# VectorE takes a finished block's statistics, expert choice and slots behind the step's shift, low part and maximum

### What is the reference?

```python
# x: (1, 4096, 256) float32; E = 8 experts, H = 512, top 2 of 8
def attn(z):                       # one head, causal
    Q, K, V = z @ Wq.T, z @ Wk.T, z @ Wv.T
    s = where(causal, Q @ K.T / sqrt(256), -inf)
    return softmax(s) @ V @ Wo.T
def ffn(z):                        # mixture of experts
    p = softmax(z @ Wg)            # 8 logits of each token
    keep the two largest p, scaled to sum 1, as scores
    return sum over the two experts e of
           score[e] * (relu(z @ W1[e] + b1[e]) @ W2[e] + b2[e])
x = x + attn(layernorm(x))         # layernorm: (x - mean) / sqrt(var + 1e-5)
x = x + ffn(layernorm(x))
```

### Which lines change?

In VectorE's list the statistics of the new rows are cut off from `attention_out` and made a function of their own, `x1_statistics`. In the step it is called behind `shift` and `p_low`, ahead of `running_max`. `choose` and `slots` are called behind `running_max` and no longer at the head of the step. No instruction is added or removed, and the other engines' lists stay as they are.

```diff
                 ins.then_inc(logit_ready, 1)
+
+            def x1_statistics(b):
                 for k in range(2):
                     dve.wait_ge(x1_done, 2 * b + k + 1)
                     V.bn_stats(stat2[:, k], x1[:, k]).then_inc(x1_stats1, 1)
@@
                 for p in at_step(T_STEP, s):
                     xt_low(p, ps_x)
-                for b in at_step(L_STEP, s):
-                    choose(b)
-                    if b == NP2 - 1:
-                        w2_low(0)
-                for b in at_step(R_STEP, s):
-                    slots(b)
                 for b in range(NP2):
                     if s == last(b) + 1:
                         max_of_queries(b)
@@
                 u = unit_ahead(s, LOW_AHEAD)
                 if u is not None:
                     p_low(u)
+                for b in at_step(OUT_STEP, s):
+                    x1_statistics(b)
                 if s < NU:
                     running_max(s)
+                for b in at_step(L_STEP, s):
+                    choose(b)
+                    if b == NP2 - 1:
+                        w2_low(0)
+                for b in at_step(R_STEP, s):
+                    slots(b)
                 for p in at_step(T_STEP, s):
                     if p + 2 < NP2:
                         x_statistics(p + 2)
```

### Where does the old version spend its time?

One profiled execution on the slowest core, in us unless ns is written; L12 is line 12 of the kernel. 1 busy time (PEld: TensorE's weight loads), 2 busy tenths in 40 slices (PEclk: granted clock), 3 DMA queues, 4 the chain that ended last, 5 costly groups with the idle time before them and its releaser, 6 DMA issues.

```text
span 811.5 us, 18238 instructions
## 1 busy us (share of the span) xinstructions
PE 735.4 (91%) x5523; PEld 698.1 (86%) x5524; DVE 566.3 (70%) x1403; ACT 416.5 (51%) x837; POOL 300.5 (37%) x446
## 2 busy tenths in 40 slices
PE   6888898998999999999999997808999999999995
PEld 5888898998999999999999996707988998899994
DVE  3687777876768686767676888657666666666663
ACT  3656556664556575656565775632343434433342
POOL 6125564343235050414050503131444444444444
PEclk9999999998999999999999998958999999999998
DMA  6001221111111010000010431672444444444443
GB/s 214 34 28 53 66 80 63 37 60 40 40 40 41 15 53 27 28 27 27 18 38 1 157 105 56 204 262 47 80 79 72 74 75 78 77 70 75 77 74 40
DMA packets 46113, 55.43 MB, mean 68 GB/s; under 512 B 4832, under 2 KB 41440, under 8 KB 45792
## 3 DMA queue, kind: packets, MB, share of 16 engines
q1 hardware_dynamic: 31088, 34.63, 14.2%
q0 software_dynamic: 13568, 18.90, 12.9%
q10 hardware_dynamic: 1392, 1.07, 0.4%
HBM read 30.43 MB, written 24.15 MB: 67 GB/s over the span
## 4 chain that ended last, share of the span: by engine, by line
PE 76%; DVE 11%; issue 3%; ACT 3%; DMA 2%; POOL 2%; ACTq 1%; DVEq 0%; POOLq 0%; SPq 0%
PE ps L424 46%; PE ps L512 8%; PE ps L516 7%; PE ps L514 7%; PE ps L626 4%; PE ps L602 2%; DVE ring_lo L844 2%; DVE x L931 2%; DVE stat L940 1%; DVE pair_max L888 1%; DMA w_lo<-in_L_ffn_W 1%; POOL xg_rows L1268 1%; DVE ring L914 1%; DMA wg_sb<-in_L_ffn_Wg 1%; DVE w_lo L844 1%
## 5 line engine op out<-in xcount | busy, mean ns | idle before, releaser
L512 PE MATMUL ps<-v_hi,p_hi 128*128 128x266 f32 x528 | 159.3, 302 | 19.2 <-DVE ring_lo L844 18.7
L1292 POOL DMA_INDIRECT out<-y_sb,xf x71 | 110.5, 1557 | 157.0 <-ACT y_sb L815 124.4
L424 PE MATMUL ps<-q_hi,xt_hi 128*128 128x256 f32 (+1 forms) x544 | 155.0, 285 | 0.1
L424 PE MATMUL ps<-q_lo,xt_hi 128*128 128x256 f32 (+1 forms) x544 | 153.6, 282 | 0.0
L424 PE MATMUL ps<-q_hi,xt_lo 128*128 128x256 f32 (+1 forms) x544 | 153.4, 282 | 0.0
L516 PE MATMUL ps<-v_hi,ring_lo 128*128 128x266 f32 x528 | 152.8, 289 | 0.0
L514 PE MATMUL ps<-v_lo,p_hi 128*128 128x264 f32 x528 | 152.4, 289 | 0.0
L512 PEld LDWEIGHTS ps<-v_hi,p_hi 128*128 128x128 f32 x528 | 101.5, 192 | 24.8 <-issue 17.8
L691 ACT COPY ring<-ps 128x512 f32<-128x512 f32 (+1 forms) x136 | 77.9, 573 | 68.5 <-PE ps L424 68.5
L424 PEld LDWEIGHTS ps<-q_hi,xt_hi 128*128 128x128 f32 x544 | 103.8, 191 | 0.3 <-ACT ring L691 0.3
L424 PEld LDWEIGHTS ps<-q_lo,xt_hi 128*128 128x128 f32 x544 | 103.9, 191 | 0.0
(11 more groups left out here) (187 smaller groups left out, 1687.6 us busy)
## 6 DMA issues: line engine op xcount, KB each, us to landing
xf<-xg_rows SPq DMA_DIRECT2D x71, 130.0 KB, 2.3
w_lo<-in_L_ffn_W SPq DMA_DIRECT2D x16, 512.0 KB, 3.8
x_res<-in_L_attn_in_features SPq DMA_DIRECT2D x16, 256.0 KB, 2.9
out<-x SPq DMA_DIRECT2D x16, 256.0 KB, 2.2
ring<-in_L_attn_in_features SPq DMA_DIRECT2D x8, 256.0 KB, 2.8
b_sb<-in_L_ffn_b SPq DMA_DIRECT2D x1, 2048.0 KB, 7.2
x_early<-in_L_attn_in_features SPq DMA_DIRECT2D x6, 256.0 KB, 6.6
out<-y_sb,xf POOLq DMA_INDIRECT x71, 3.8
```

The source lines that it names most:

```text
L424: ins = nc.tensor.matmul(dst, a, b, start=start and k == 0, stop=stop and k == n - 1, skip_group_check=not check)
L512: nc.tensor.matmul(ps_o[:, j], hi, v_hi[:, kt], start=i == 0 and n == 0, stop=False, skip_group_check=True)
L1292: G.indirect_dma_start(out=out, out_offset=bass.IndirectOffsetOnAxis(ap=xf[:, u, C_TOK:C_TOK + 1].bitcast(U32), axis=0), in_=y_sb[:, u], i ...
```

### What were the times without the change?

| what | value |
|---|---|
| time of the kernel before, median of 3 runs | 809.68 us (808.25 to 811.67) |
| the profiled execution's own time | 813.24 us |
| its span in the trace | 811.5 us |
| PE (matmuls) busy | 735.4 us, 91% |
| DVE (VectorE) busy | 566.3 us, 70% |
| ACT (ScalarE) busy | 416.5 us, 51% |
| POOL (GpSimd) busy | 300.5 us, 37% |
| mean granted TensorE clock | 0.969 of full speed |
| chain that ended last: PE, DVE, issue, ACT | 76%, 11%, 3%, 3% of the span |

### What was predicted before the run?

The prediction took TensorE to bound attention, with VectorE reaching the end around a block's last product. Savings of 11 and 1 us less 3 us given back made -9 us from 809.7, about 801; predicted 801.5 us, range 796 to 807.

### What happened to the run time?

New time over old: 1.0201, so slower.

The changed kernel takes 826.71 us (median of 4 runs, 825.12 to 829.28); the kernel before, on the same chip, takes 809.27 us. The ratio on record is 1.0201, 95% interval 1.0181 to 1.0221 (the two medians alone give 1.0216): some 2% slower, where a gain of 1% was forecast, and outside the range.

A forecast was written before the change was run, and what follows sets the result against it.

The forecast's parts named there:

- What bounds the kernel: In attention TensorE bounds; VectorE reaches the end only around a block's last product; the feed-forward part doesn't change.
- Statistics and choice, 2.4 us, leave the chain ahead of the low part.: At a block boundary, statistics (0.95 us) and choice (1.45 us) go behind the low part that releases TensorE.
- 11 us of the 18.7 us of waits for low parts are saved.: In attention, TensorE's 20 waits for the low part of the exponentials, 18.7 us in total, shrink by 11 us.
- a typical wait of 0.9 us should go whole: TensorE's typical low-part wait, 0.9 us, is less than the 2.4 us taken off the chain, so it vanishes.
- 1 us of the waits for the block maximum is saved.: TensorE's 5 waits for a block's maximum, 9.0 us in total, shrink by 1 us.
- Rank counting may catch TensorE once or twice: In attention TensorE may wait at rank counting once or twice, within the 3 us given back.
- 3 us given back: Loss of 0.2 us for each of 16 blocks, from delayed high and low parts and perhaps rank counting.
- ScalarE held up behind GpSimd's factor: Statistics end about 1.3 us later, so ScalarE, already standing 0.81 us for the factor before normalising, stands that much longer.
- The strongest way to the other side: ScalarE held up 1.7 us or more at each of 16 blocks; 13 us lost against 9 saved; slower: chance 0.08.

### Why was the prediction wrong?

The prediction was 801.5 us; the kernel took 826.71 us, 1.0201 of the time before. The main cause is the place of the choice: TensorE's rank product, which comes three steps after a block's last product and stands ahead of the next scores in TensorE's fixed order, needs masks that GpSimd makes from the choice. The change puts the choice behind one more shift, low part and running maximum, 0.6 us each, so in most blocks the masks ended some 9.0 us after the block's division and no longer 7.2 to 7.8; the rank product had been due at about 8.2 to 8.7 us in most of them. TensorE stood there 24.7 us in 12 times, where it had stood once for 5.8. With the choice alone put back to the head of the step the kernel took 818.19 us, 1.0084 of before, and the stretch from the fifth block's division to the last's fell from 407.8 to 399.0 us. The second cause, nearly as large, is the place of the slots, in the first blocks: with the slots alone put back it took 1.011 of before, and the first four intervals fell from 81.0 to 75.1 us.

Point by point:

- **What bounds the kernel.** That TensorE bounds attention, that VectorE reaches the end at block boundaries, and that the feed-forward part doesn't change, was right: from the last division to the end it is 287.0 us before and 286.2 after.
- **"Statistics and choice, 2.4 us, leave the chain ahead of the low part."** Half wrong. At the boundary of block 11 the statistics ended at 362.25 us; their own step's low part started at 362.75, and the one that released TensorE at 366.68 started at 365.93, a step later. So the statistics stay ahead of it wherever they stand in their own step; only the choice's 1.45 us leave. With the statistics alone moved, TensorE's wait for low parts stayed at 19.9 us (18.7 before), and the last eight intervals took 313.01 us against 313.02. Over the whole kernel that move took 0.997 of the time before (0.9948 to 0.9993).
- **"11 us of the 18.7 us of waits for low parts are saved."** Right in kind, too large in size. The wait fell by 9.8 us, to 8.9, but much of that was no gain, since TensorE now stood for the rank product in the same interval. With the whole change and the rank product, slots and scatter a step later, the wait for low parts was 15.2 us, 3.5 less than before. The gain is real where nothing takes it: there the last eight intervals took 309.2 us, 3.8 less than before, 0.48 us an interval. The step "a typical wait of 0.9 us should go whole" failed too: at block 10 it went from 0.85 to 0.42 us.
- **"1 us of the waits for the block maximum is saved."** It didn't come: 9.2 us against 9.0.
- **"Rank counting may catch TensorE once or twice", inside 3 us given back.** This is the step that failed. The prediction gave it no sum of its own; the wait came in 11 blocks more and took 18.9 us more in total. The 1.1 us of room between GpSimd's last mask and the rank product could be read from the trace before: at block 11 the mask ended at 367.31 us and the product started at 368.43. Three VectorE operations of 0.6 us, 1.8 us, were put into a path with 1 us of room, so some 0.8 us an interval had to come out, as it did (0.85, for instance, from block 13 to 14). With the choice alone put back the rank waits fell to 8.1 us in 3 times.
- **ScalarE held up behind GpSimd's factor.** The mechanism is real, its wait grew from 19.2 to 41.4 us, but almost nowhere at a price that the runs show: with the statistics alone moved it was 32.2 us, and that kernel was not slower. The price was seen where slots came late. In the first blocks, only a few steps apart, `slots` behind the running maximum came 3.4 us later against the next block's division, at block 2. GpSimd then began that block's scatters, four in a row of 1.0 to 1.3 us each, at 104.31 us, so that they were under way when the next block's statistics ended at 107.00, and ScalarE stood 4.5 us for the factor with the high parts behind it. In the kernel with statistics and slots behind and the choice ahead, moving the scatters of blocks 1 and 2 behind the factor and masks of the block that follows took the ratio from 1.0084 to 1.0029; the granted clock of the intervals from block 2 to 3 and 3 to 4 rose with it, from 0.85 and 0.94 to 0.92 and 1.00. With the slots ahead as well the ratio was 0.997. In the trace most of the rest is a wait of TensorE for the slots themselves (1.1 us at block 3), since in this kernel the rank counts share a bank of PSUM, TensorE's output memory, with the products that make the next values. The prediction named ScalarE's delay, but as a small, even one, and gave the slots no price at all.
- **The strongest way to the other side** (ScalarE without room at every block, 814 us) had the sign but not the cause, and its time was still 13 us short.

The two prices about add: by the divisions, the choice is worth 7.8 to 8.8 us from the fifth block on and the slots 5.9 to 6.7 us ahead of it, beside an attention that grew by 13.9 us. What stays open: with choice and slots behind and the statistics put back the kernel took 1.0145, less than 1.0201. Its trace is that of its longest execution (827.3 us; four of six took 822 to 824), and is no shorter than the changed kernel's.

GpSimd's trace shows that it took the short factor only behind the waiting scatters, as its list has them (the statistics ended at 107.00 us, the factor began at 109.72, right behind the fourth scatter). The Trainium skill, "PSUM — Partial Sum Buffer", section "Engine vs sequencer instructions", says the same as a rule: the queues of ScalarE, VectorE and GpSimd are strictly first in, first out, and TensorE's matmuls start in program order. By that rule the rank product, too, holds up the scores behind it, and the trace of the changed kernel agrees: at block 11 the product started at 378.22 us, after 1.91 us of waiting, and the scores at 378.45.

### What carries over to other kernels?

Before work is put later on one engine, follow every one of its results to its reader on the other engines, and read the room there from the trace: when the last piece came and when the reader started. Here a side path with 1 us of room took 1.8 us of delay and passed on 0.8, though it showed in the list of waits before at the last block alone. And look whether the low-priority work that moves feeds an engine which serves something urgent in the same order: here a shift of a few microseconds in the first four intervals cost 5.9 to 6.7 us, nearly as much as the late choice in the other eleven, 7.8 to 8.8. And a wait that shrinks is no gain until the next wait behind it is read too.

### What did the runs show of the hardware?

The price of a wait of TensorE isn't its length alone. At block 11 of the changed kernel TensorE stood 1.91 us for the masks, and the next twelve score products took 2.76 us; the next twelve of the same kind took 1.43 (chain: start us, us, what):

```profile
378.45 2.76 PE ps L424 x12
...
382.96 1.43 PE ps L424 x12
```

In the 3 us before, TensorE was busy for 1.31 us at a granted clock of 1.00. The granted clock of the stretch from 378 to 382 us was 0.57, so most of it ran at the lower level, 1.2 GHz; the interval from this block to the next grew by 2.00 us where its neighbours grew by 0.85. Which wait is followed by the slow clock changes from kernel to kernel: with the slots put back it was not this interval that stood out (43.15 us, granted clock 1.00) but those from block 10 to 11 (41.80 us, 39.43 before) and 12 to 13 (46.13, 43.78 before), both with a granted clock of 0.96 against 1.00 before, and with waits of the same 1.9 us.
